# Sigmoid by its own function, for two units between two table loads, in a fused attention and fractal-dimension block

### What does this kernel compute?

```python
# layer 0: x = x + gamma * (v @ softmax(v^T v)) + v, with v = group_norm(x)
# layer 1, on h = group_norm(x):
x = (h - h.min()) / (h.max() - h.min() + EPS)
measures = stack([box_sum(x, k) for k in (2, 4, 8, 16)], -1)   # per channel
log_m = log(measures + EPS)
alphas = einsum('bhwcs,s->bhwc', log_m, lr_c) / sum(lr_c ** 2) # slope over the scales
excite = sigmoid(relu(alphas.mean((1, 2)) @ w1 + b1) @ w2 + b2)
a = log_m - log_m.mean(-1)
b = alphas[..., None] * log_r, less its mean
sim = (a * b).sum(-1) / (norm(a) * norm(b) + EPS)
alpha_norm = (alphas - moving_mean) / sqrt(moving_var + BN_EPS) * gamma + beta
x = x * excite
out = sim * sigmoid(alpha_norm) + (1 - sim) * x                # added to layer 0's result
```

### What was edited?

The sigmoid becomes one activation of the function Sigmoid, which lies in another table than logs and exponentials. In every second iteration the table is loaded, two sigmoids (of u-3 and u-2) and the rest's square of u-1 are done, and the first table is loaded again. The last step of the inverse writes into the first PSUM region, similarity reads it there and writes into the norm's buffer. `turn(u)` therefore waits for the similarity of u-3. The fourth log comes ahead of the third's users (VectorE takes fourth minus first before later minus earlier), the first log of the next unit is taken within the inverse's steps, product and gated part change places on VectorE, GpSimd's addition into the output goes behind the row sums, and TensorE does ten products of constants in every second unit.

```diff
...
@@ -451,17 +451,17 @@
                 u, v, y = i, i - 1, i - 3
                 if v >= 0:
                     rest_of_norm(v)
-                if 0 <= y < LATE:
-                    second_part(y)
                 if u + 1 < UNITS:
                     if y >= 0:
-                        pool.wait_ge(tail_done, y + 1)
+                        pool.wait_ge(product_ready, y + 1)
                     fours(u + 1)
                     eights(u + 1)
                 if u == UNITS - 2:
                     square_curve(u)
                 if v >= 0:
                     whole_norm(v)
+                if 0 <= y < LATE:
+                    second_part(y)
                 if u != UNITS - 2:
                     square_curve(u)
 
@@ -611,6 +611,9 @@
 
                 f, n = of(u)
                 pe.wait_ge(logged[0], u + 1)
+                if u >= 3:
+
+                    pe.wait_ge(similar, u - 2)
                 for j in range(ROWS):
                     ins = t.transpose(first[:, j * W:(j + 1) * W], h_half[:, f, n * ROWS + j, :], ident[:, :])
                 ins.then_inc(turned, 1)
@@ -651,6 +654,9 @@
                     turn(u)
                 pe.wait_ge(rest_ready, u)
                 box(u, 2, third_ps)
+                if u % 2 == 0 and u < UNITS - 2:
+                    pe.wait_ge(logged[1], u + 1)
+                    keep_at(second, 10)
             turn(UNITS - 1)
 
 
@@ -745,30 +751,25 @@
                 a.activation(n, n, ACT.Square, scale=REST_SCALE).then_inc(rest_squared, 1)
 
             def square_linear(u):
-                if u >= SIMI_RING:
+                if u >= UNITS - 2:
                     act.wait_ge(tail_done, u - SIMI_RING + 1)
+                elif u >= SIMI_RING:
+                    act.wait_ge(similar, u - SIMI_RING + 1)
                 act.wait_ge(lin_ready, u + 1)
                 a.activation(simi[u % SIMI_RING], line[u % RING], ACT.Square, scale=LINEAR_SCALE).then_inc(linear_squared, 1)
 
-            def sigmoid(u, part):
+            def sigmoid(u):
 
                 f, lk = u // CHUNKS, line[u % RING]
-                if part:
-                    act.wait_ge(sigmoid_steps, 3 * u + part)
-                if part == 0:
-                    ins = a.activation(lk, lk, ACT.Exp, bias=col[:, GB + f:GB + f + 1], scale=col[:, GS + f:GS + f + 1])
-                elif part == 1:
-                    ins = a.activation(lk, lk, ACT.Ln, bias=1.0)
-                else:
-                    ins = a.activation(lk, lk, ACT.Exp, scale=-1.0)
-                ins.then_inc(sigmoid_steps, 1)
+                act.wait_ge(rest_ready, u + 1)
+                a.activation(lk, lk, ACT.Sigmoid, bias=col[:, GB + f:GB + f + 1], scale=col[:, GS + f:GS + f + 1]
+                             ).then_inc(sigmoid_ready, 1)
 
             def invert(u, part):
 
                 n = norm[u % NORM_RING]
                 if part == 0:
                     act.wait_ge(z_ready, u + 1)
-                    act.wait_ge(sigmoid_steps, 3 * (u + 1))
                     a.activation(n, n, ACT.Ln, bias=TINY).then_inc(invert_steps, 1)
                     return
                 act.wait_ge(invert_steps, 3 * u + part)
@@ -777,7 +778,11 @@
                 elif part == 2:
                     a.activation(n, n, ACT.Ln, bias=ROOT_EPS).then_inc(invert_steps, 1)
                 else:
-                    a.activation(n, n, ACT.Exp, scale=-1.0).then_inc(inv_ready, 1)
+                    inverse = first[:, :] if u <= UNITS - 4 else n
+                    if u <= UNITS - 4:
+
+                        act.wait_ge(logged[0], u + 4)
+                    a.activation(inverse, n, ACT.Exp, scale=-1.0).then_inc(inv_ready, 1)
 
             def gate_unit(u):
 
@@ -789,41 +794,52 @@
 
 
             for i in range(UNITS - 1):
-                u, v, w = i, i - 1, i - 2
-                log(u, 0)
+                u, v, w, y = i, i - 1, i - 2, i - 3
+                pair = i % 2 == 0 and i
+                if u == 0:
+                    log(u, 0)
+                if y >= 0:
+                    invert(y, 3)
+                if pair:
+                    a.preload_act_table_set("sigmoid_and_others")
+                    if y >= 0:
+                        sigmoid(y)
+                    square_rest(v)
+                    sigmoid(w)
+                    a.preload_act_table_set("natural_log_exp_and_others")
                 log(u, 1)
-                if v >= 0:
+                if v >= 0 and not pair:
                     square_rest(v)
                 log(u, 3)
-                if u:
+                if u and not pair:
                     offset(u)
                 log(u, 2)
-                if u == 0:
+                if u == 0 or pair:
                     offset(u)
                 if u == UNITS - 2:
                     break
-                for k in range(4):
-                    if w >= 0:
-                        invert(w, k)
-                    if k == 0 and v >= 0:
-                        square_linear(v)
-                    if v >= 0 and k < 3:
-                        sigmoid(v, k)
+                if w >= 0:
+                    invert(w, 0)
+                if v >= 0:
+                    square_linear(v)
+                if w >= 0:
+                    invert(w, 1)
+                log(u + 1, 0)
+                if w >= 0:
+                    invert(w, 2)
 
 
             a0, b0, c0, z0 = UNITS - 4, UNITS - 3, UNITS - 2, UNITS - 1
-            for k in range(3):
-                invert(a0, k)
+            invert(a0, 0)
+            invert(a0, 1)
             log(z0, 0)
+            invert(a0, 2)
             invert(a0, 3)
             square_linear(b0)
             log(z0, 1)
             square_rest(c0)
             log(z0, 3)
-            sigmoid(b0, 0)
             log(z0, 2)
-            sigmoid(b0, 1)
-            sigmoid(b0, 2)
             offset(z0)
             act.wait_ge(gate_arg, 1)
             a.activation(gate[:, 4:6], gate[:, 2:4], ACT.Exp).then_inc(gate_exp, 1)
...
@@ -860,12 +877,11 @@
             invert(c0, 3)
             gate_next()
             square_linear(z0)
-            sigmoid(z0, 0)
             gate_next()
-            sigmoid(z0, 1)
-            gate_next()
-            sigmoid(z0, 2)
-            gate_next()
+            a.preload_act_table_set("sigmoid_and_others")
+            sigmoid(z0)
+            a.preload_act_table_set("natural_log_exp_and_others")
+            gate_next(2)
             invert(z0, 0)
             gate_next()
             invert(z0, 1)
@@ -914,8 +930,8 @@
             wait_own()
             done(d.tensor_tensor(cols(GB), y, prm[:, 2, :], ALU.mult))
             wait_own()
-            done(d.tensor_tensor(cols(GB), cols(GB), prm[:, 1, :], ALU.subtract))
-            done(d.tensor_scalar(y, y, -1.0 / SLOPE, None, ALU.mult))
+            done(d.tensor_tensor(cols(GB), prm[:, 1, :], cols(GB), ALU.subtract))
+            done(d.tensor_scalar(y, y, 1.0 / SLOPE, None, ALU.mult))
             wait_own()
 
             def roots_diag(vec, at, ready):
@@ -1148,18 +1164,24 @@
 
             def similarity(y):
                 dve.wait_ge(inv_ready, y + 1)
-                s = simi[y % SIMI_RING]
-                done(d.tensor_tensor(s, s, norm[y % NORM_RING], ALU.mult))
-
-            def product(y, made):
-                dve.wait_ge(dve_done, made)
-                d.tensor_tensor(norm[y % NORM_RING], line[y % RING], simi[y % SIMI_RING], ALU.mult).then_inc(product_ready, 1)
-
-            def gated(y, made):
+                s, n = simi[y % SIMI_RING], norm[y % NORM_RING]
+                d.tensor_tensor(n if y < UNITS - 4 else s, s, first[:, :] if y <= UNITS - 4 else n, ALU.mult
+                                ).then_inc(similar, 1)
+
+            def product(y):
+                dve.wait_ge(similar, y + 1)
+                dve.wait_ge(sigmoid_ready, y + 1)
+                n = norm[y % NORM_RING]
+                if y < UNITS - 4:
+                    dve.wait_ge(tail_done, y + 1)
+                d.tensor_tensor(n, line[y % RING], n if y < UNITS - 4 else simi[y % SIMI_RING], ALU.mult
+                                ).then_inc(product_ready, 1)
+
+            def gated(y):
 
                 dve.wait_ge(ut_stored[y % UT_RING], 16 * (y // UT_RING + 1))
-                dve.wait_ge(dve_done, made)
-                d.scalar_tensor_tensor(slot[:, y, :], simi[y % SIMI_RING], -1.0, slot[:, y, :], ALU.add, ALU.mult
+                dve.wait_ge(similar, y + 1)
+                d.scalar_tensor_tensor(slot[:, y, :], norm[y % NORM_RING], -1.0, slot[:, y, :], ALU.add, ALU.mult
                                        ).then_inc(tail_done, 1)
 
             def squared_norm(v):
...
 
@@ -1286,19 +1308,18 @@
                 w, y = u - 2, u - 3
                 if y >= 0:
                     similarity(y)
-                    similar = own.now()
                 row_pairs(u + 1)
                 if y >= 0:
-                    product(y, similar)
+                    gated(y)
```

(31 more changed lines are left out.)

### Where does the old version spend its time?

How to read it: one execution, slowest core, us unless ns; L and a number is a source line. 1 busy time by engine, 2 the same in 40 slices (tenths; PEclk the granted TensorE clock), 3 DMA queues, 4 the chain that set the end, 5 groups by cost and what they waited for, 6 DMA issues and landing times. The chain is left out here.

```text
span 759.0 us, 11477 instructions; the slowest of 8 cores (748.4 to 759.0 us)
## 1 busy us (share of the span) xinstructions
PE 569.3 (75%) x4584; PEld 537.5 (71%) x4584; DVE 572.0 (75%) x735; ACT 474.6 (63%) x502; POOL 306.1 (40%) x252
## 2 busy tenths in 40 slices
PE   7999999999999787787878888878778788500000
PEld 6999988888899786776767888867768677500000
DVE  0000169877785789999999999999999999999641
ACT  0000020000005899999999989999999999895900
POOL 2000001500005656767667377677676776210000
PEclk9888899999999999999999998999999999855555
DMA  8988003444302557768778686688676875999998
GB/s 237 293 252 267 12 1 127 152 166 163 115 0 54 133 122 142 173 136 176 151 146 174 132 164 136 138 160 174 135 171 139 167 139 104 227 256 335 318 333 309
DMA packets 46549, 127.69 MB, mean 168 GB/s; under 512 B 5248, under 2 KB 21664, under 8 KB 44448
## 3 DMA queue, kind: packets, MB, share of 16 engines
q0 software_dynamic: 12960, 47.19, 34.6%
q1 hardware_dynamic: 33536, 79.77, 32.2%
HBM read 48.31 MB, written 46.14 MB: 124 GB/s over the span
## 5 line engine op out<-in xcount | busy, mean ns | idle before, releaser
L586 PE MATMUL region<-band,t 128*128 128x128 f32 x2504 | 315.9, 283 | 78.4 <-POOL t L416 22.5
L586 PEld LDWEIGHTS region<-band,t 128*128 128x128 f32 x2504 | 298.8, 197 | 91.3 <-issue 42.8
L733 ACT ACTIVATE logs<-region 128x1024 f32<-128x1024 f32 x64 | 63.0, 1045 | 116.5 <-PE region L601 111.6
L540 PE MATMUL region<-logs 128*128 128x256 f32 x512 | 111.2, 379 | 0.0
L540 PEld LDWEIGHTS region<-logs 128*128 128x128 f32 x512 | 97.1, 190 | 13.1
L733 ACT ACTIVATE region<-region 128x1024 f32<-128x1024 f32 x64 | 67.2, 1051 | 12.1 <-PE region L586 12.0
L490 PE MATMUL region<-big 128*64 128x193 f32 x256 | 72.8, 371 | 2.3 <-DMA big<-in_xw 2.3
L428 POOL TENSOR_TENSOR logs<-logs 128x1024 f32<-128x1024 f32 x32 | 65.5, 2045 | 22.3 <-DVE logs L1274 22.2
L491 PE MATMUL region<-big 128*64 128x193 f32 x256 | 72.8, 371 | 0.0
L1152 DVE TENSOR_TENSOR logs<-logs 128x1024 f32<-128x1024 f32 x32 | 48.3, 1511 | 17.9 <-ACT logs L780 17.9
L434 POOL DMA_DIRECT2D logs<-logs x31 | 27.4, 883 | 81.8 <-ACT logs L745 81.5
(11 more groups left out here) (209 smaller groups left out, 1202.3 us busy)
## 6 DMA issues: line engine op xcount, KB each, us to landing
logs<-logs POOLq DMA_DIRECT2D x62, 512.0 KB, 4.9
out<-big SPq DMA_DIRECT2D x60, 512.0 KB, 8.8
logs<-in_xc SPq DMA_DIRECT2D x16, 1024.0 KB, 4.8
big<-in_xw SPq DMA_DIRECT2D x14, 1024.0 KB, 14.2
out<-logs POOLq DMA_DIRECT2D x28, 512.0 KB, 8.5
t<-out SPq DMA_DIRECT2D x20, 512.0 KB, 15.0
logs<-out SPq DMA_DIRECT2D x8, 512.0 KB, 16.5
big<-in_xw SPq DMA_DIRECT2D x3, 512.0 KB, 8.1
```

Source lines behind the costliest of these rows:

```text
L540: ins = t.matmul(by_row[:, :, r, :], xt[:, n % XT_RING, at + r, jh, :], weights[:, jh, :], start=(jh == 0), stop=(jh == 1))
L586: ins = t.matmul(dst[:, j * W:(j + 1) * W], part, band[:, k, :], start=(part is parts[0]), stop=(part is parts[-1]))
L733: a.activation(dst[:, :], src[:, :], ACT.Ln, bias=EPS, scale=scale).then_inc(logged[k], 1)
```

### How fast was the old version?

| | |
|---|---|
| median of 3 runs | 760.94 us (760.59 to 763.33) |
| profiled execution | 760.91 us, span 759.0 us (slowest of 8 cores; the others 748.4 to 758.6) |
| busy in the span | PE 569.3, DVE 572.0, ACT 474.6, POOL 306.1 us |
| matmuls of the box sums | 2504 instructions, 283 ns each, two to one matmul of the program |

### What did the forecast say?

ScalarE was taken to set the pace, with a chain through TensorE at 13.3 us a unit against 12.9 of ScalarE's own work. Taking 0.35 us off about 28 units gave 10 us, so 751 us, range 742 to 762.

### What happened to the run time?

Run time stayed within half a per cent, up by 0.26%.

The changed kernel took 763.48 us (median of 20 runs, 762.30 to 766.09) beside 761.33 us for the kernel before (20 runs, 759.67 to 763.63): a ratio of 1.0026, 95% interval 1.0016 to 1.0035. The forecast was 751 us. The profiled execution took 763.35 us, its span on the slowest core 761.3 us.

A forecast was written before the change was run, and what follows sets the result against it.

The forecast's parts named there:

- ScalarE set the pace before: Long middle stage: ScalarE busy for all 19.00 us of 485 to 504 us, one unit taking 13.54 us.
- The chain that was forecast: From one even iteration's offset to the next, through TensorE's odd unit and ScalarE's line: about 26.6 us, 13.3 a unit.
- The forecast's 10.3 us: TensorE's box sums and turn of the odd unit, if POOL is no longer late: some 10.3 us.
- I take 0.35 us off each of about 28 units: 10 us: Unit stage: gain per unit, set against 13.54 us in the steady stretch and 13.85 in the mean of thirteen units.
- The loads with their three activations: Part of the chain on ScalarE: table loads with three activations, 5.4 us.
- the six activations: Part of the chain on ScalarE, between one log and the loads: 5.7 us.
- handovers: Passing of work between engines along the chain, included in its sum of about 26.6 us.
- The prediction's own way to the other side: Drains around loads and TensorE's burst stretch a pair beyond 27.7 us, say 28.3: about 767 us; slower had chance 0.15.
- That the late offset is the fault and its return would help: Experiment's rival, no chance given: chain from late offset through TensorE sets the pace; earlier offset saves 0.92 us a pair, 750 us.
- That the constant products delay TensorE: Experiment's rival, no chance given: TensorE's ten constant products set the pace, so removing the loads gives no fall, 763 us.

### Why was the prediction wrong?

**The main cause.** The kernel was forecast at 751 us and took 763.48 instead of 761.33, because the steady stage gained next to nothing. Two changes of opposite sign met in it. The new order of the instructions (two units' sigmoids together, the offset last in every second iteration) costs 0.91 us for two units, and the Sigmoid function with its two table loads wins 0.95 us, so a pair of units takes 26.92 us where it took 26.96. With the three-step sigmoid put back into the new order, a pair took 27.87 us. What then makes the kernel 0.26% slower was found at the ends of the unit stage: from its first log to the gate's exponential behind it, it takes 435.50 us instead of 433.64 (means of eight cores, one profiled execution each), of which the middle 28 units give 0.64 us back and the two ends add 2.50. The ends' causes are shown by runs below. That they are the whole 2.15 us of the slowest core's time is not shown, as single cores differ by -0.9 to +5.1 us. The nearest to it is the run with the offset ahead of the third log in every iteration, which shortened both ends: 433.86 us from first log to gate, with the same pair of units.

**What held.**
- ScalarE set the pace before: 28 activations in 26.96 us, without a gap.
- The loads are on the path at full price. Doubling them made the shortest pair 29.49 us, 2.57 us longer. Taking them out (with Exp in Sigmoid's place) gave a kernel 9.0 us faster than the one before, where the changed kernel is 2.2 us slower; the loads' 2.57 us a pair could not all be won, as other engines then hold the pair.
- The chain that was forecast is the one that closes: from the even unit's offset through TensorE's box sums and turn to the odd unit's third log 11.44 us (forecast 10.3 and the offset), then ScalarE's line back to the next even offset. With the next unit's first log moved behind the inverse's third step, which added 0.2 us to ScalarE's line in each unit, that second part grew by 0.2 us, and the pair went to 27.14 us. (The forecast's 10.3 us stands beside pieces of 2.0, 2.0, 3.8, 1.0 and 2.0, which add up to 10.8; the trace has about 10.0 us of box sums and turn, so this slip did not carry the miss.)

**The step that failed: "I take 0.35 us off each of about 28 units: 10 us."** The 28 units gave 0.64 us. Two terms of that step are off by about the same amount.
- The chain was summed to 26.6 us a pair and is 26.92. The loads with their three activations were put at 5.4 us and take 5.93 (472.19 to 478.12 us); the six activations were put at 5.7 and take 5.88. The 0.25 us that the forecast had for handovers and its slightly long other pieces cover a part of these 0.7 us. A load costs 1.28 us of its own, and the activation ahead of it isn't overlapped: a switch takes 1.39 us (0.09 and 1.30) and 1.41 us (0.12 and 1.29), 2.80 us for both. This is 14 times 0.32, or 4.5 us.
- The comparison was with a wrong base. 0.35 us lies between the gain over the steady 13.54 us (0.24) and that over a mean of 13.85 us which held slower units (over the 28 units the mean was 13.70). Such units stand in the kernel after as much as before, most of them around unit 16, where the second half of the channels begins: the offsets of units 14 to 20 are 85.12 us apart before and 85.06 after. A gain in the steady chain takes nothing off them. The undisturbed unit before was 13.48 us; the forecast's 13.3 and 0.35 stand for 13.65, and 28 times 0.17 is 4.8 us.

A page of the Trainium skill bears on the first term, "ScalarE: Activation LUTs", section "What ACT_TABLE_LOAD costs": about 1283 ns for the load and 1380 ns for a drain, 2.66 us a switch. The load agrees with this trace (1283 ns). The drain does not show: with the switch inside a full line of activations it costs 0.1 us. By the page's figures the two switches would be an estimated 5.3 us of each pair, and the change would have lost heavily; the measurement decides, 2.80 us.

**What the forecast left out: the ends.**
- At the last unit TensorE waits 3.93 us for the late offset, and no constant products stand there. Its next 28 instructions take 6.14 us instead of 3.36, at 1.2 GHz (granted clock 0.51) instead of 2.4. With products put there too, the stretch from the last even offset to the gate fell from 19.87 to 17.87 us in the mean and was 17.8 to 17.9 us on all cores. This is as large as the whole loss. Without the table loads it was 17.79 us too: the wait was then 2.30 us, and the clock stayed at 1.00.
- At the start the first paired iteration has one sigmoid to do and pays both loads, and ScalarE waits 2.23 us for VectorE's rest between them. Up to unit 2 the kernel needs 1.70 us more. With the offset ahead of the third log this stretch was 0.91 us shorter, and without the loads 1.00 us shorter; together this is a little more than the 1.70.

**The rivals.** The prediction's own way to the other side was a pair stretched beyond 27.7 us by drains around the loads and by TensorE's burst, up to 767 us. It did not come: the pair is 26.92 us. That the late offset is the fault and its return would help fell for the steady stage: with the offset ahead of the third log in even iterations too, a pair took 26.94 us, as VectorE then released TensorE just as late. Only the ends gained by it, 1.6 us from first log to gate. That the constant products delay TensorE fell by the trace for the steady stage: they run from 479.20 to 481.70 us, and the even offset ends at 482.09.

**How much was there to win.** Without any load the median pair was still 26.6 us. VectorE has 22 passes of 1.135 us a pair, and the collision with GpSimd only moved to another pass. The similarity, with one operand in PSUM, fell from 1511 to 1217 ns over the run, and the row pairs, which stand behind it, rose from 1325 to 1642 ns: of 29 in the kernel after, 15 overlap with GpSimd's square and take 1980 ns in the mean, and the other 14 take 1279. "SBUF — State Buffer" of the Trainium skill, section "SBUF: two separate sides", has it that a VectorE instruction with two SBUF inputs and a GpSimd one that reads SBUF exclude each other. The rows agree: the similarity had two such inputs before, and now, with one in PSUM, it keeps 1216 ns where it overlaps with the square (27 times), while the row pairs, with both inputs in SBUF in either kernel, are held up.

### What carries over to other kernels?

A function that needs another table pays when the activations it saves outlast the switches: here 3.78 us of activations against 2.80 us of switches, for two units. Before counting such a gain, price the order that it needs, with the same trace: here each step directly behind its source cost 0.14 us, and TensorE's late start, which the late offset brought, a wait of 0.54 us a pair. Compare a computed chain with the undisturbed iteration, not with a mean; and when a pipeline is made burstier, look at its first and last iteration: here TensorE, idle ahead of the last unit, fell to the lower clock.

### What did the runs show of the hardware that was not expected?

- Table loads behind each other start 1.28 us apart (566.59, 567.88, 569.16 us), alternating between two tables.
- An activation that reads the output of the one just before it starts 1.09 us after it instead of 0.945. A table load starts 0.09 to 0.12 us later behind an activation than the next activation would.
- TensorE's clock: after 3.97 us of idle ahead of the constant products, 20 instructions took 4.13 instead of 2.50 us; after 3.93 us ahead of the last unit, 28 took 6.14 instead of 3.36 us. At the same place, with waits of 2.30 us (no loads) and of 0.54 us (products put there), the 28 ran at full clock.
- A VectorE instruction that overlaps with GpSimd's square took 1980 ns instead of 1279 with both inputs in SBUF, and 1216 ns with one of them in PSUM.
